# Expert tiles placed between the tiles of a state-space mixer, with paired levels and the rows finished at the end

## Chip, core and metric

The kernel runs on one core of a Trainium2 chip. Its engines work in parallel, each through its own queue in order: TensorE (PE, with weight loads as PEld), VectorE (DVE), ScalarE (ACT), GpSimd (POOL) and SyncE (SP, which only issues transfers here). The metric is the device time of one execution in microseconds. All data are fp32.

## The reference

The input x has 2 x 1024 tokens of 256 features. Both branches read its layer norm:

```python
xn = _layernorm(x, axis=-1)
s = _L0_attn_ref(xn, ...)            # mixer: 64 heads of 8, state 128
g = _silu(_L0_ffn_ref(xn, ...))      # 8 experts of width 512, one per token (argmax)
x = x + s * g
```

The mixer projects xn to a gate (512), to x, B and C (512 + 128 + 128) and to dt (64), runs a causal convolution of four taps and a silu over x, B and C, and then the recurrence over time: a token's output is the sum over earlier tokens of its sequence of (C_t . B_s) x decay(s to t) x dt_s x_s. The result, times silu(gate), is normalized by its root mean square over 512 columns and projected to 256. The expert branch sends each token to one expert: silu(xn Wg) * (xn Wu), then Wd, times the routing probability.

## The kernel before

Tokens lie in 16 tiles of 128, eight per sequence, in four groups of four tiles for the convolution. Three stages follow one another.

**Start.** Loads, layer norm, transposes of xn, the routing. The tokens are sorted by expert: POOL scatters xn to x_by_expert in DRAM, 23 tiles of 128 rows, each of one expert. Group 0's convolution (ten blocks of 128 channels x 512 tokens: six of x, B and C, four of the gate) runs meanwhile.

**Mixer.** schedule() writes one list of steps and every engine walks it. Within a tile of 128 tokens the recurrence is cut into seven levels: at level l the tokens whose bit l is 1 take from those in the same block of 2^(l+1) whose bit l is 0. Steps of tile t: "pair" (for two tiles: sums of the decays by constant 0/1 matrices on PE, L801 and L804, exponentials on ACT), "head" (C.B on PE, L810; transposes of x, L815; on DVE the masked products GM and, at L1150, the level-0 weights W1), on POOL sources(t) (L485 to L506: seven scalings of x by slot, one per level and one for the state), "turn" (L820: decays along time for all levels; transposes L825 to L829), "mid" (PE: six levels of four 64-column matmuls, L838, the old state L851, the new one L858; DVE: a scale and an add per level, then the state and the gate product), "norm" (a square on ACT) and "tail" (projection, L867, and the row's sum of squares, L871). While tile t is in its mid step, head and turn of tile t+1 and two or three convolution blocks of the next group (L790, for tiles 0 to 11; taps L1100 and silu L1119 on DVE) stand around it. carry(q), the first three columns of a group, is done by DVE.

PE writes into two rings of PSUM banks: three "A" banks (pair, head, turn, tail) that ACT empties, and five "D" banks (head, convolution, mid) that DVE empties. PE may be at most three, or five, chunks ahead. SP writes each tile's output rows to DRAM.

**Experts.** After the last tile 23 expert tiles run on their own pairs of banks: transposes (L892), gate and up (L904, 16 matmuls), down (L914). Eight weight slots lie in the space of the mixer's tiles; the first four are loaded from tile 12 on, the rest afterwards. For each expert tile POOL gathers the mixer's rows of these tokens, computes the inverse norm, and scatters the finished rows to final_rows; SP copies these to the output at the very end.

## Time and profile before

| | |
|---|---|
| median of 3 runs | 531.93 us (529.46 to 534.98) |
| profiled execution, its own time | 530.6 us |
| its span, first to last instruction | 528.8 us |
| busy in the span: PE, PEld, DVE, ACT, POOL | 449.9, 370.7, 374.2, 171.3, 286.9 us |
| mean granted clock of PE | 0.912 |
| DRAM traffic | 65.81 MB, mean 124 GB/s |

The span and what lies around it make the profiled execution's time. Matmuls are pipelined: a row's busy time overlaps that of the next, so the cost of one is read from start to start. A matmul of fp32 shows as two instructions. A granted clock of 1.00 is 2.4 GHz, 0.50 is 1.2 GHz. Lines such as L940 are helpers that many operations share.

### The profile page before, as it was taken

To read this page: it belongs to the slowest core of one execution; us is meant where nothing else is said; L and a number is where in the kernel's file an instruction comes from. 1 tells how busy PE (TensorE), PEld (TensorE's weight loads), DVE (VectorE), ACT (ScalarE), POOL (GpSimd) and SP (SyncE) were. 2 spreads that over 40 slices of the span, in tenths; PEclk is the share of its full clock that TensorE was granted. 3 is DMA by queue.
4 is the path that set the end of the run, shared out by engine and by line. 5 is a ranking of instruction groups with operands and counts; after the bars stand their busy time and mean duration, and the time that the engine had idled before them with its cause. 6 is when DMAs were issued, how large, how long until landed. Compare 5 with 4: busy or idle time off the path is not lost.

```text
span 528.8 us, 7903 instructions
## 1 busy us (share of the span) xinstructions
PE 449.9 (85%) x2730; PEld 370.7 (70%) x2730; DVE 374.2 (71%) x827; ACT 171.3 (32%) x378; POOL 286.9 (54%) x267
## 2 busy tenths in 40 slices
PE   1785587979999989997989999997969888999970
PEld 1672245566877777966667799986859878998960
DVE  5317789999989999869999898992325444544550
ACT  2631743233334332351423423211313222332320
POOL 3101749685678558764549689970224434443450
PEclk9858689788999979997969999997989999999995
DMA  8996210000000000000000000393999999997224
GB/s 279 290 171 81 101 50 2 1 0 11 11 1 11 12 0 12 11 20 1 1 0 12 12 12 10 77 377 110 369 334 311 308 341 343 349 374 264 62 80 169
DMA packets 43264, 65.81 MB, mean 124 GB/s; under 512 B 3700, under 2 KB 28280, under 8 KB 43032
## 3 DMA queue, kind: packets, MB, share of 16 engines
q1 hardware_dynamic: 39512, 54.13, 33.4%
...
## 4 chain that ended last, share of the span: by engine, by line
PE 52%; DVE 21%; DMA 13%; issue 5%; ACT 4%; SPq 3%; POOLq 0%; POOL 0%; DVEq 0%; ACTq 0%
PE BANK L838 11%; DMA ARENA<-x_by_expert 11%; DVE ARENA L1100 7%; DVE ARENA L940 7%; PE BANK L790 7%; PE BANK L904 7%; PE BANK L867 5%; PE BANK L914 4%; PE BANK L851 3%; PE BANK L764 2%; PE BANK L858 2%; PE BANK L820 2%; PE BANK L871 2%; PE BANK L801 2%; SPq L381 1%
## 5 line engine op out<-in xcount | busy, mean ns | idle before, releaser
L503 POOL TENSOR_TENSOR ARENA<-ARENA 128x512 f32<-128x512 f32 x112 | 142.8, 1311 | 5.6 <-issue 4.4
L838 PEld LDWEIGHTS BANK<-ARENA 128*128 128x128 f32 x768 | 91.9, 199 | 12.8 <-DVE ARENA L1119 7.6
L838 PE MATMUL BANK<-ARENA 128*128 128x64 f32 x768 | 92.2, 281 | 7.1 <-DVE ARENA L1119 7.1
L790 PE MATMUL BANK<-ARENA,W_MAIN 128*128 128x512 f32 x160 | 79.1, 644 | 12.7 <-DVE ARENA L1119 11.5
L904 PEld LDWEIGHTS BANK<-ARENA 128*128 128x128 f32 x736 | 87.2, 195 | 3.3 <-issue 2.3
L904 PE MATMUL BANK<-ARENA 128*128 128x128 f32 x736 | 87.7, 278 | 1.6 <-ACT ARENA L727 1.1
L790 PEld LDWEIGHTS BANK<-ARENA,W_MAIN 128*128 128x128 f32 x160 | 31.6, 208 | 50.2 <-issue 29.4
L562 POOL DMA_INDIRECT final_rows<-ARENA x23 | 24.2, 1052 | 65.3 <-DVE ARENA L1274 65.3
L940 DVE TENSOR_TENSOR ARENA<-ARENA 128x256 f32<-128x256 f32 (+9 forms) x79 | 57.9, 733 | 0.8
L1100 DVE SCALAR_TENSOR_TENSOR ARENA<-BANK,CONVC,ARENA 128x511 f32<-128x511 f32 (+2 forms) x72 | 53.4, 746 | 6.0 <-ACT ARENA L637 4.1
L940 DVE TENSOR_TENSOR BANK<-BANK,ARENA 128x256 f32<-128x256 f32 (+1 forms) x112 | 52.4, 468 | 2.7
L940 DVE TENSOR_TENSOR ARENA<-ARENA,BANK 128x256 f32<-128x256 f32 (+1 forms) x112 | 50.5, 450 | 0.6
L914 PE MATMUL BANK<-ARENA 128*128 128x256 f32 x184 | 44.4, 387 | 0.0
L518 POOL TENSOR_TENSOR ARENA<-ARENA 128x512 f32<-128x512 f32 x16 | 20.4, 1278 | 44.2 <-ACT ARENA L681 44.2
L1265 DVE SCALAR_TENSOR_TENSOR ARENA<-ARENA,BANK 128x256 f32<-128x256 f32 x23 | 9.7, 422 | 44.6 <-ACT ARENA L733 44.6
L549 POOL DMA_INDIRECT ARENA<-mixer_rows,ARENA x23 | 22.2, 965 | 34.2 <-DVE ARENA L1247 34.2
L676 ACT ACTIVATE ARENA<-BANK 128x512 f32<-128x512 f32 x16 | 9.6, 597 | 86.2 <-PE BANK L820 86.1
L914 PEld LDWEIGHTS BANK<-ARENA 128*128 128x128 f32 x184 | 34.3, 196 | 4.0
L1244 DVE SCALAR_TENSOR_TENSOR ARENA<-ARENA 128x512 f32<-128x512 f32 x23 | 15.9, 692 | 29.6 <-ACT ARENA L722 29.6
...
L867 PE MATMUL BANK<-W_OUT,ARENA 128*128 128x256 f32 x128 | 32.1, 396 | 1.9 <-DVE ARENA L940 1.9
L609 ACT ACTIVATE BANK<-ARENA 128x512 f32<-128x512 f32 x24 | 14.4, 601 | 59.3 <-DVE ARENA L940 33.3
(127 smaller groups left out, 688.9 us busy)
## 6 DMA issues: line engine op xcount, KB each, us to landing
ARENA<-in_w_gate SPq DMA_DIRECT2D x23, 512.0 KB, 4.9
ARENA<-in_w_up SPq DMA_DIRECT2D x23, 512.0 KB, 6.0
ARENA<-in_w_down SPq DMA_DIRECT2D x23, 512.0 KB, 8.3
...
mixer_rows<-ARENA SPq DMA_DIRECT2D x16, 128.5 KB, 2.0
ARENA<-in_x SPq DMA_DIRECT2D x4, 512.0 KB, 5.4
...
out_dram<-final_rows SPq DMA_DIRECT2D x4, 512.0 KB, 5.9
```

The source lines that it names most:

```text
L503: nc.gpsimd.tensor_tensor(out=XS[par][:, slot, :].rearrange("p (a h) -> p a h", a=HD), in0=E2[par][:, slot, :].unsqueeze(1).to_broadcast([ ...
L518: nc.gpsimd.tensor_tensor(out=Y[par], in0=XBC[q % 2][:, 0:HB, cols_of(t)], in1=ETS[par].unsqueeze(1).to_broadcast([P, HB, P]), op=ALU.mult ...
L549: pool.indirect_dma_start(out=ZG[k % FXN], out_offset=None, in_=o_dram, in_offset=bass.IndirectOffsetOnAxis(ap=TOKENS[:, k:k + 1], axis=0) ...
L562: pool.indirect_dma_start(out=z_dram, out_offset=bass.IndirectOffsetOnAxis(ap=TOKENS[:, k:k + 1], axis=0), in_=FY[k % 2], in_offset=None). ...
L790: ins = nc.tensor.matmul(bank[:, :], lhsT=W_MAIN[:, k, i * P:(i + 1) * P], rhs=XNT[:, k, t * GW:(t + 1) * GW], start=(k == 0), stop=(k == ...
L838: ins = nc.tensor.matmul(bank[:, at:at + 64], lhsT=XS[par][:, lev - 1, blk * P:(blk + 1) * P], rhs=odd(GM[par][:, lev - 1, :], lev), start ...
L867: nc.tensor.matmul(bank[:, 0:DM], lhsT=HG[par][:, blk, :], rhs=W_OUT[:, blk, :], start=(blk == 0), stop=(blk == HB - 1))
L904: ins = nc.tensor.matmul(bank[:, f * P:(f + 1) * P], lhsT=WEXP[:, k % WSLOTS, at + j * DFF + f * P:at + j * DFF + (f + 1) * P], rhs=FXT[pa ...
L914: ins = nc.tensor.matmul(BX[par][:, DM:2 * DM], lhsT=FH[k % 3][:, j * P:(j + 1) * P], rhs=WEXP[:, k % WSLOTS, at:at + DM], start=(j == 0), ...
L940: return nc.vector.tensor_tensor(out=out, in0=a, in1=b, op=op)
L1100: ins = nc.vector.scalar_tensor_tensor(out=acc[:, off:], in0=bank[:, 0:GW - off], scalar=CONVC[:, blk, j:j + 1], in1=acc[:, off:], op0=ALU ...
L1244: nc.vector.scalar_tensor_tensor(out=FG[par], in0=FT[par], scalar=1.0, in1=FG[par], op0=ALU.add, op1=ALU.mult).then_inc(fa_ready, 1)
```

## The change

Expert work moves into the mixer's list of steps. A unit k is: gate product of expert tile k-2 and its scatter ("fy"), gate and up of tile k ("gu"), transposes of k+1 ("tx"), down of k-1 ("dn"). Tiles 0 to 9 hold two units, one ahead of the mid step and one between turn and tail; tiles 10 to 14 hold one. Expert work uses the same two rings of banks: two D chunks for gu, an A chunk for tx and for dn. There are two weight slots instead of eight. Units no longer wait for the mixer's rows: the scatter writes only the expert's gate to gate_rows, and the rows of tiles 0 to 11 are loaded, multiplied and added in three blocks near the end ("fin"), those of tiles 12 to 15 one by one ("last").

The levels are paired: levels 2j and 2j+1 share one matmul of 128 columns per block of channels, with 64 source rows of each, and level 6 is done alone with 64 source rows; level 0 becomes one of them and W1 goes. This needs the source rows of x and dt in sorted order: "head" writes x to XS and SP's sort_rows sends it to DRAM (source_rows) and back by six loads of 64 rows. ACT sorts B and C once per group ("sort"), and head has three more matmuls. The decays along time move from turn to pair (L820 before), where ACT spreads their exponentials. carry moves to POOL.

```diff
-WSLOTS = 8
+WSLOTS = 2
...
+UNITS = [2] * 10 + [1] * 5
...
+def expert_unit(k):
+    steps = [("tx", 0, 0)] * (k == 0)
+    if k > 1:
+        steps.append(("fy", k - 2, 0))
+    if k < NT:
+        steps.append(("gu", k, 0))
+    if k + 1 < NT:
+        steps.append(("tx", k + 1, 0))
+    if 0 < k <= NT:
+        steps.append(("dn", k - 1, 0))
+    return steps
...
+            def sort_rows(t):
+                par = t % 2
+                sp.wait_ge(a_moved, a_of("head", t))
+                sp.dma_start(xr_dram[t], XS[par][:, SUF, :]).then_inc(rows_out, 16)
+                sp.wait_ge(rows_out, 16 * (t + 1))
+                for j in range(PAIRS):
+                    if t > 1:
+                        sp.wait_ge(d_moved, d_of("mid", t - 2, 1 + j))
+                    for half in range(2):
+                        rows = xr_dram[t].rearrange("(q o m) c -> q o m c", o=2, m=1 << 2 * j + half)[:, 0, :, :]
+                        sp.dma_start(XS[par][half * 64:half * 64 + 64, j, :], rows).then_inc(rows_in[par][j], 16)
...
+                if kind == "gu" and t + WSLOTS < NT:
+                    sp.wait_ge(d_written, d_of("gu", t, 1))
+                    load_gate_up(t + WSLOTS)
+                if kind == "dn":
+                    if t + WSLOTS < NT:
+                        sp.wait_ge(a_written, a_of("dn", t))
+                        load_down(t + WSLOTS)
+                    if t + FXN < NT:
+                        sp.wait_ge(d_moved, d_of("gu", t, 1))
+                        load_rows(t + FXN)
...
+                    pool.wait_ge(d_moved, d_of("mid", t - 2))
+                scaled(slice(0, 64), TOP, SUF)
+                for j in range(PAIRS):
+                    pool.wait_ge(rows_in[par][j], 32 * (t // 2 + 1))
                     nc.gpsimd.tensor_tensor(
-                        out=XS[par][:, slot, :].rearrange("p (a h) -> p a h", a=HD),
-                        in0=E2[par][:, slot, :].unsqueeze(1).to_broadcast([P, HD, HEADS]),
-                        in1=XT[par].rearrange("p (a h) -> p a h", a=HD), op=ALU.mult).then_inc(x_scaled, 1)
+                        out=E2[par][:, j, :], in0=E[:, j, par, :], in1=XS[par][:, j, DIN:],
+                        op=ALU.mult).then_inc(e2_ready, 1)
+                    pool.wait_ge(e2_ready, 4 * t + 2 + j)
+                    scaled(slice(0, P), j, j)
+                pool.wait_ge(x_scaled, t * XSLOTS + 1)
+                scaled(slice(0, P), SUF, SUF)
+            def carry(q):
+                if q > QB:
+                    pool.wait_ge(taps_done, nth_acc(q - QB, BLOCKS - 1))
...
+                if kind == "fy":
...
+                    pool.wait_ge(fy_made, t + 1)
+                    pool.indirect_dma_start(
+                        out=g_dram, out_offset=bass.IndirectOffsetOnAxis(ap=TOKENS[:, t:t + 1], axis=0),
+                        in_=FY[par], in_offset=None).then_inc(g_scattered[par], 16)
...
+                    def spread(columns, source):
+                        for c in range(2):
+                            for r in range(2):
+                                ins = nc.scalar.activation(ET[(t + c) % 4][r * HEADS:(r + 1) * HEADS, columns],
+                                                           source[c * HEADS:(c + 1) * HEADS, :], ACT.Exp)
+                        ins.then_inc(a_moved, 1)
+                    spread(slice(0, 64), bank[:, 2 * P:2 * P + 64])
+                    act.wait_ge(a_written, a + 3)
...
+                if kind == "sort":
+                    q = t
...
+                    act.wait_ge(d_moved, conv_of(q, HB + 1 + HB))
+                    if q > 0:
+                        act.wait_ge(d_written, d_of("head", q * GT - 1))
+                    for w in range(2):
+                        for lev in range(2 * PAIRS):
+                            at = lev % 2 * 64
+                            ins = nc.scalar.activation(
+                                BC[:, w, lev // 2, :, at:at + 64].rearrange("p c (q m) -> p c q m", m=1 << lev),
+                                bit(XBC[q % 2][:, HB + w, :].rearrange("p (c n) -> p c n", c=GT), lev, w), ACT.Copy)
+                    ins.then_inc(bc_sorted, 1)
...
+                    for j in range(PAIRS):
+                        nc.tensor.matmul(bank[:, j * P:(j + 1) * P], lhsT=BC[:, 0, j, t % GT, :],
+                                         rhs=BC[:, 1, j, t % GT, :], start=True, stop=True)
...
-                    nc.tensor.matmul(bank[:, :], lhsT=DAR[t // 2 % 2][:, par, :, :].rearrange("p r h -> p (r h)"),
-                                     rhs=CONST[:, C_REACH:C_REACH + 4, :].rearrange("p m t -> p (m t)"),
-                                     start=True, stop=True).then_inc(a_written, 1)
-                    bank = bank_a(a + 1)
                     nc.tensor.transpose(bank[:, 0:P], XBC[q % 2][:, HB, cols_of(t)], ident())
-                    pe.wait_ge(w1_ready, t + 1)
-                    nc.tensor.transpose(bank[:, P:2 * P], W1[par], ident())
                     pe.wait_ge(w0_ready, t + 1)
-                    nc.tensor.transpose(bank[:, 2 * P:3 * P], W0[par], ident()).then_inc(a_written, 1)
+                    nc.tensor.transpose(bank[:, P:2 * P], W0[par], ident()).then_inc(a_written, 1)
...
-                    for lev in range(1, LEVELS):
-                        if lev % 2 == 1:
-                            bank = bank_d(d + lev // 2)
-                        pe.wait_ge(x_scaled, t * XSLOTS + lev)
...
+                    for j in range(PAIRS):
+                        bank = bank_d(d + 1 + j)
+                        pe.wait_ge(x_scaled, t * XSLOTS + 2 + j)
                         for blk in range(HB):
-                            at = ((lev - 1) % 2) * HB * 64 + blk * 64
-                            ins = nc.tensor.matmul(bank[:, at:at + 64], lhsT=XS[par][:, lev - 1, blk * P:(blk + 1) * P],
-                                                   rhs=odd(GM[par][:, lev - 1, :], lev), start=True, stop=True)
-                        if lev % 2 == 0:
-                            ins.then_inc(d_written, 1)
+                            ins = nc.tensor.matmul(bank[:, blk * P:(blk + 1) * P],
+                                                   lhsT=XS[par][:, j, blk * P:(blk + 1) * P],
+                                                   rhs=GM[par][:, j, :], start=True, stop=True)
+                        ins.then_inc(d_written, 1)
...
+                if kind == "fin":
+                    dve.wait_ge(fin_loaded[t], 16 * 3)
...
+                    for c in range(GT):
+                        of = t * GT + c
+                        ins = nc.vector.scalar_tensor_tensor(out=ZG[t][:, c, :], in0=ZO[t][:, c, :], scalar=RNORM[:, of:of + 1],
+                                                             in1=ZG[t][:, c, :], op0=ALU.mult, op1=ALU.mult)
+                    ins.then_inc(fin_chain, 1)
+                    dve.wait_ge(fin_chain, t + 1)
+                    tt(ZX[t], ZX[t], ZG[t], ALU.add).then_inc(fin_made, 1)
+                if kind == "last":
```

**PE, tile 2**, from its convolution blocks on. Before (L790 convolution, L838 levels, L851 and L858 state, L820 to L829 turn, L867 and L871 tail of tile 1):

```order
L810 MATMUL BANK<-ARENA 128x128
L815 MATMUL BANK<-CONST,ARENA 128x128 x4
L790 MATMUL BANK<-ARENA,W_MAIN 128x512 x6
L838 MATMUL BANK<-ARENA 128x64 x24
L851 MATMUL BANK<-ARENA 128x128 x4
L858 MATMUL BANK<-ARENA 128x512
L820 MATMUL BANK<-CONST,ARENA 128x512
L825 MATMUL BANK<-CONST,ARENA 128x128
L827 MATMUL BANK<-CONST,ARENA 128x128
L829 MATMUL BANK<-CONST,ARENA 128x128
L867 MATMUL BANK<-W_OUT,ARENA 128x256 x4
L871 MATMUL BANK<-CONST,ARENA 128x1 x4
```

Now (L899 convolution, L1009 gate and up, L998 transposes of the next expert tile, L1019 down, L948 top level, L957 paired levels, L970 and L977 state, L939 and L941 turn):

```order
L899 MATMUL BANK<-ARENA,W_MAIN 128x512 x6
L1009 MATMUL BANK<-ARENA 128x128 x16
L998 MATMUL BANK<-CONST,ARENA 128x128 x2
L1019 MATMUL BANK<-ARENA 128x256 x4
L948 MATMUL BANK<-ARENA 128x64 x4
L957 MATMUL BANK<-ARENA 128x128 x12
L970 MATMUL BANK<-ARENA 128x128 x4
L977 MATMUL BANK<-ARENA 128x512
L939 MATMUL BANK<-CONST,ARENA 128x128
L941 MATMUL BANK<-CONST,ARENA 128x128
L1009 MATMUL BANK<-ARENA 128x128 x16
L998 MATMUL BANK<-CONST,ARENA 128x128 x2
```

An expert unit stands before the mid step and another between the turn and the tail, which comes after these rows; the levels have 16 matmuls instead of 24, and the 512-wide L820 is gone from here.

**POOL, from the sources of tile 0 on.** Before (L503 scalings; L518 the skip term Y of tile 0, L526 the zero state, L492 exponentials of tile 1), the rows behind sources(0):

```order
L518 TENSOR_TENSOR ARENA<-ARENA 128x512
L526 TENSOR_TENSOR ARENA<-ZERO 128x512
L492 TENSOR_TENSOR ARENA<-ARENA,DT 128x448
L503 TENSOR_TENSOR ARENA<-ARENA 128x512 x7
L518 TENSOR_TENSOR ARENA<-ARENA 128x512
L529 TENSOR_TENSOR ARENA<-ARENA 128x512
```

Now, the last rows of sources(0), then those up to tile 0's state (L595 exponentials, L577 scalings, L614 and L617 carry of group 1, L643 Y, L651 the zero state):

```order
L595 TENSOR_TENSOR ARENA<-ARENA 128x64
L577 TENSOR_TENSOR ARENA<-ARENA 128x512
L595 TENSOR_TENSOR ARENA<-ARENA 128x64
L577 TENSOR_TENSOR ARENA<-ARENA 128x512 x2
L614 TENSOR_TENSOR ARENA<-ARENA,CONVC 128x18
L614 TENSOR_TENSOR ARENA<-ARENA,CONVC 128x6x2
L617 TENSOR_TENSOR ARENA<-ARENA 128x6x2
L614 TENSOR_TENSOR ARENA<-ARENA,CONVC 128x6
L617 TENSOR_TENSOR ARENA<-ARENA 128x6
L643 TENSOR_TENSOR ARENA<-ARENA 128x512
L651 TENSOR_TENSOR ARENA<-ZERO 128x512
```

The carry, which DVE's first block of group 1 waits for, now stands behind sources(0) on POOL, and so ahead of Y.

**SP, in the mixer.** Before, from the last of the zeroed slots to the first expert rows:

```order
L409 DMA x_by_expert<-ARENA 128x11x258
L410 DMA mixer_rows<-in_x 2048x256
L411 DMA mixer_rows<-ZERO 2x257
L412 DMA mixer_rows<-ZERO 2x256
L417 DMA mixer_rows<-ARENA 128x257 x13
L423 DMA ARENA<-x_by_expert 128x258 x4
```

Now, one expert unit and the head of tile 3 around it (L486 a tile's output rows, L462 and L469 sort_rows, L418 to L427 weights for the unit after next):

```order
L486 DMA mixer_rows<-ARENA 128x256
L462 DMA source_rows<-ARENA 128x576
L469 DMA ARENA<-source_rows 64x576
L469 DMA ARENA<-source_rows 64x1x576 x5
L418 TENSOR_LOAD EXPERT_OF
L418 ISA x2
L420 ISA
L420 DMA ARENA<-in_w_gate 128x2x512
L420 DMA ARENA<-in_w_up 128x2x512
L426 TENSOR_LOAD EXPERT_OF
L426 ISA x2
L427 ISA
L427 DMA ARENA<-in_w_down 128x4x256
```

SP walks the list of steps now: it waits for the store of the sorted rows before it issues their loads, and weight loads stand between one tile's sort and the next.

## Rows read from the trace of the kernel before

**Rows 1.** The page: its span, and the granted clock in 40 slices.

```profile
span 528.8 us, 7903 instructions
...
PEclk9858689788999979997969999997989999999995
```

**Rows 2.** Busy time by stage: stretch, length, busy us and instructions of each engine, clock, DMA share.

```profile
74.15:365.10 290.95, 271.58 (x1624) 217.01 (x1624) 263.38 (x514) 94.61 (x217) 205.15 (x160) 0.93 0.09 31
365.10:512.60 147.50, 133.10 (x966) 125.14 (x966) 66.19 (x180) 44.62 (x93) 57.07 (x66) 0.98 0.83 280
```

**Rows 3.** Timeline of PE in tiles 13 and 14: start, us, engine, line, count.

```profile
323.68 2.03 PE L801 MATMUL BANK<-ARENA,CONST 128*128 128x128 f32 x16
...
326.43 5.47 PE L838 MATMUL BANK<-ARENA 128*128 128x64 f32 x48
331.74 1.11 PE L851 MATMUL BANK<-ARENA 128*128 128x128 f32 x8
...
338.01 5.47 PE L838 MATMUL BANK<-ARENA 128*128 128x64 f32 x48
```

**Rows 4.** Timeline of PE in the expert stage.

```profile
487.09 3.73 PE L904 MATMUL BANK<-ARENA 128*128 128x128 f32 x32
490.66 0.38 PE L892 MATMUL BANK<-CONST,ARENA 128*128 128x128 f32 x2
...
492.61 3.73 PE L904 MATMUL BANK<-ARENA 128*128 128x128 f32 x32
```

**Rows 5.** Timeline of PE in a tile with convolution blocks; brackets: idle before.

```profile
176.62 5.32 PE L790 MATMUL BANK<-ARENA,W_MAIN 128*128 128x512 f32 x12
181.78 3.68 PE L838 MATMUL BANK<-ARENA 128*128 128x64 f32 x32
187.45 3.67 PE L838 MATMUL BANK<-ARENA 128*128 128x64 f32 x16 [1.99 <-DVE ARENA L1119]
190.92 2.02 PE L851 MATMUL BANK<-ARENA 128*128 128x128 f32 x8
```

**Rows 6.** Timeline of DVE in tile 13.

```profile
328.07 0.41 DVE L940 TENSOR_TENSOR ARENA<-ARENA 128x256 f32<-128x256 f32 x1
...
328.74 1.16 DVE L940 TENSOR_TENSOR ARENA<-ARENA 128x256 f32<-128x256 f32 x1
...
331.06 0.41 DVE L940 TENSOR_TENSOR ARENA<-ARENA,BANK 128x256 f32<-128x256 f32 x1
...
333.87 0.70 DVE L940 TENSOR_TENSOR BANK<-BANK,ARENA 128x512 f32<-128x512 f32 x1
```

**Rows 7.** Groups of equal instructions, DVE: count, busy us, mean ns, idle before.

```profile
L1100 DVE SCALAR_TENSOR_TENSOR ARENA<-BANK,CONVC,ARENA 128x511 f32<-128x511 f32 x24 | 17.8, 740 | 4.3 <-ACT ARENA L637 4.1 <-ACT ARENA L634 0.2
...
L1119 DVE SCALAR_TENSOR_TENSOR ARENA<-BANK,ARENA 128x512 f32<-128x512 f32 x24 | 16.4, 685 | 2.4 <-ACT BANK L609 2.0
...
L1269 DVE SCALAR_TENSOR_TENSOR ARENA<-ARENA 128x256 f32<-128x256 f32 x23 | 11.2, 486 | 2.6
```

**Rows 8.** The same, POOL.

```profile
L503 POOL TENSOR_TENSOR ARENA<-ARENA 128x512 f32<-128x512 f32 x112 | 142.8, 1311 | 5.6 <-issue 4.4
...
L562 POOL DMA_INDIRECT final_rows<-ARENA x23 | 24.2, 1052 | 65.3 <-DVE ARENA L1274 65.3
```

**Rows 9.** The same, ACT.

```profile
L676 ACT ACTIVATE ARENA<-BANK 128x512 f32<-128x512 f32 x16 | 9.6, 597 | 86.2 <-PE BANK L820 86.1
...
L586 ACT ACTIVATE ARENA<-BANK 128x256 f32<-128x256 f32 x16 | 5.4, 402 | 0.0
```

**Rows 10.** DMA issues: queue, count, KB each, median us to landing.

```profile
ARENA<-in_w_up SPq DMA_DIRECT2D x23, 512.0 KB, 6.0
...
mixer_rows<-ARENA SPq DMA_DIRECT2D x16, 128.5 KB, 2.0
```

**Rows 11.** Timeline of DVE before and at the end of tile 0's mid step.

```profile
71.21 0.69 DVE L1119 SCALAR_TENSOR_TENSOR ARENA<-BANK,ARENA 128x512 f32<-128x512 f32 x1
...
105.14 0.68 DVE L940 TENSOR_TENSOR ARENA<-ARENA 128x512 f32<-128x512 f32 x1
```

755 lines of the change are left out of this document (380 added, 375 removed).

## The prediction

> **What bounds the kernel now.** I read the stages first. The mixer takes 74.2 to 365.1 and the experts 365.1 to 512.6 [rows 2]. In the mixer stage PE and DVE are both busy about nine tenths of the time (271.6 and 263.4 of 291.0), while the DMA share is 0.09; in the expert stage it is the reverse, DMA 0.83, DVE at 66.2 of 147.5, POOL at 57.1. Two stages with different limits run one after the other, and each leaves idle what the other is short of. Then I looked for what sets the pace inside each.
>
> A mixer tile without convolution blocks starts its L838 group at 326.43 and the next tile's at 338.01: 11.58 us with no gap on PE and the clock at 1.00 [rows 1, 3]. Every second tile adds the pair step, 2.03 [rows 3] and one more matmul, about 2.1 from start to start. So 12.6 per tile. Three convolution blocks take 176.62 to 181.78, 1.72 a block [rows 5]; 30 blocks lie in the stage. PE's own work is then 16 x 12.6 + 30 x 1.72 = 253 of the 291. The other 38 are waits for DVE in the convolution tiles, and their echo: after PE stood still for 1.99 us at 185.5, waiting for L1119, sixteen L838 instructions took 3.67 us where forty-eight take 5.31 (326.43 to 331.74), and the eight L851 at 190.92 took 2.02 [rows 3, 5]. That is the lower of the clock's two levels, 1.2 instead of 2.4 GHz, from 187.5 to about 193, worth 3 us more; PEclk has it as the dips to 7 and 8 in the middle slices [rows 1].
>
> An expert tile at full clock takes 487.09 to 492.61, 5.52 us, with 32 L904 instructions in 3.57 (0.111 each) [rows 4]. 23 of them are 127 of the 147.5; the rest is mostly waiting for rows and weights.
>
> So PE holds 380 us of work in a stretch of 438, and it is the engine that a merged schedule would be left with.
>
> **The change, part by part: PE.** Levels: 48 instructions (5.31) become 24 of 128 columns at 0.111, 2.68, and eight for the top level with 64 weight rows. No row has 64-row weights; eight instructions cost between half and all of eight L838 instructions (0.111 each), 0.44 to 0.88. I take 0.88, since only the row count differs from that row. The Trainium skill ("TensorE: Matmul & The Clock Gate", section LDWEIGHTS) says a load's time goes by its columns and not its rows, which would give the 0.88 too; no row here shows it. That is -1.75 a tile. Head: three more 128 x 128 matmuls, six instructions, +0.67. Turn: loses a 512-wide matmul (two instructions at 0.43, like a block's [rows 5]) and one transpose (0.11), -0.97. Pair: six matmuls instead of nine, plus a 64-wide and a 512-wide one, 2.47 instead of 2.1, +0.19 a tile. Net -1.86: 10.77 a tile, 172 for 16. With 127 and 51.6, PE has 351 after 74.2. Tiles 0 to 9 cost 10.8 + 11.0 + 4.3 = 26.1 each.
>
> **DVE.** The mid step keeps five scales (0.70 for 512 columns, one of half the width), seven adds at 0.41, two 512-wide sums and the gate product: about 8.5 [rows 6]. Head 1.1 (one 512-wide product instead of 768, and W1 gone). Convolution per group 6 x (3 x 0.74 + 0.69) + 4 x 0.69 = 20.2, 5.1 a tile [rows 7]. An expert unit: two 512-wide operations at 0.69 and one of 256 at 0.49 [rows 7], with two tiny copies 2.2. About 20 per two-unit tile with softplus, below PE's 26.1. POOL: five scalings at 1.31 instead of seven, two more of that size, small ones and two scatters at 1.05 [rows 8]: some 13. ACT gains the twelve sort copies (0.40 each, 4.8 a group) and the spread of exponentials, but stays near 15 of 26 [rows 9].
>
> **The ring of five.** Merging pays only if PE need not wait for DVE. I walked tile 1's queues with these rows. PE reaches the mid step some 12 us into a tile without pair, DVE some 15; PE may run five D chunks ahead, and the second expert unit, the tail and the next head (about 8 us) stand behind the mid step. Each chunk came free before PE wanted it. In the seven tiles with a pair step, ACT spends 0.60 and two half-sized ones on the exponentials, then eight spreads (four of 512 columns at 0.60 [rows 9], four of 64 columns at perhaps 0.27: 3.5) before it can start the convolution, and DVE comes out 1.3 us too late: 9 us in all; the three sort tiles add about 1 each. Sum 12, bounds 0 and 40 (if each of these ten also loses 3 us to the lower clock, as after the 1.99 us gap).
>
> **The round trip through DRAM.** Sorted sources now cost a store and six loads. The nearest store landed in 2.0 us [rows 10], an issue takes about 0.4. So 5 to 8 us from head to first rows, then 1.6 a level on POOL. In two-unit tiles the rows are wanted 35 us after the head: hidden. Weights likewise: the load for unit k+2 is issued when unit k's matmuls end, lands in about 8 (6.0 for the slower half and the issue) [rows 10], and is wanted a tile later.
>
> **Where it isn't hidden: the start.** Silu of the C block ends at 71.9 [rows 11]. Then ACT sorts (4.8), two tanh (1.2), pair exponentials (4.6), head (0.9): 83.4, where DVE and POOL have nothing to do. Store landed 86 to 88 (the first weights, 3.5 MB, are ahead on the queue), rows from 90, three levels and the suffix on POOL until 96. Carry now stands on POOL behind those sources, and DVE's first tap of group 1 ends with a wait for it: five small operations, between 0.3 and 0.6 each if I go down from the 1.31 of 512 columns, so 98.5. Only then come DVE's second block, two silus, the first expert's products (to 104) and mid 0. PE, in its ring, ends mid 0 at 107. Bounds 97.5 (no wait but the round trip) and 112. In the kernel before DVE closed this tile's mid step at 105.8 [rows 11]; now it is 115.
>
> **The end.** Tiles 13 to 15 have hardly any expert work (12.5, 10.8 and 10.8 on PE), POOL needs 11 a tile and writes Y behind the sources: DVE's mid 15 ends 15 us after PE's tile 14. Then three finishes (4 x 0.49 + 1.4 = 3.4 each), four last rows (0.9 each) and a store (2.4): 31. Bounds 25 (POOL in time) and 33.
>
> **Sum.** 107 + (351 - 18 already done - 11 for tile 15 = 322) + 12 + 31 = 472, against the span of 528.8. The profiled execution took 530.6, 1.8 more than its span, and lies 1.3 below the median of 531.93. So **474**.
>
> **Rivals.** (A) *DVE sets the pace.* If PE must wait out each mid step, it loses 8.5 - 5.4 = 3.1 a tile, 15 times 46: 520. For it: the 1.99 us gap [rows 5]. Against: DVE has 6 us of slack a tile. A DVE operation that took 0.41 at 328.07 took 1.16 at 328.74, with POOL at work [rows 6]; the gate product, two expert products and a softplus have that form now, +3 a tile, leaving 3 of slack. The Trainium skill ("SBUF — State Buffer", SBUF: two separate sides) has GpSimd and a VectorE operation with two SBUF inputs exclude each other for a whole instruction; by that rule the carry and the products would wait too, and the trace agrees with 1.16 against 0.41. (B) *The clock, slower than before.* If PE stands 2 us in every tile and the clock then falls, each of the 16 loses 2 + 3, 80 in all in place of 12: 542. From 4.4 us a tile on (12 + 58) the gain is gone. For it: all dips of the mixer stage follow such gaps. Against: in tiles where PE was the bound the clock was 1.00. (C) *The start hides.* No carry wait, no pair stalls, POOL in time: 97.5 + 322 + 25 + 1.8 = 446.
>
> **Numbers.** Forecast 0.72, C 0.08, A 0.12, B 0.08. Range 448 to 512: from C's edge up to start 112, stalls 40, end 33 together (322 + 185 + 2 = 509); it leaves out most of A and B. One per cent is about what a measurement of this kernel can tell from no change. Faster by over 1% takes the forecast, C and nearly all of A (0.90), within 1% a mild B (0.03), slower the rest of B (0.07).
>
> **What would show it.** Right: no stage with DMA share near 0.8 for long, PE without gaps and clock 1.00 from tile 2 on, 26 us from one tile's suffix matmul to the next in tiles 2 to 9, DVE waiting near 98 for the carry on POOL, and 30 us of DVE, POOL and DMA after PE's tile 14. Wrong: PE's longest waits on DVE's mid sums (A); PEclk of 5 to 8 in the middle slices (B); PE waiting for weights or sorted rows after tile 1; an instruction of the levels costing more than 0.12.

## The result and the profile after

| | median, us | range | ratio to before (95% interval) |
|---|---|---|---|
| before | 530.94 | 529.46 to 534.98 | 1 |
| after | 489.38 | 488.57 to 490.02 | 0.9205 (0.9149 to 0.9261) |
| forecast | 474 | 448 to 512 | |

The change makes the kernel 8% faster. The median before is now that of four executions. The time lies in the range, 15 us above the point. The profiled execution took 490.0 us, its span 488.2; the forecast's sum for the span was 472, so 16 us are to be found.

The page's slices (40 of 12.2 us, in tenths) answer to [rows 1]:

```profile
PE   0779376609999999999999999999989999998862
DVE  4504975244598483769598664649687666667578
PEclk9999669757999999999999999999999999999785
DMA  8940126622464555776575563856575624313695
```

From the tenth slice on PE is at eight or nine tenths until the last two, and from the eleventh on the clock does not dip until the last three; the DMA share is spread over the whole stretch. What stands out is the ninth slice (98 to 110 us), with PE at 0. The windows by stage (columns as in [rows 2]) say the same:

```profile
74.20:121.60 47.40, 27.06 (x134) 20.71 (x134) 18.93 (x40) 18.16 (x47) 18.40 (x26) 0.75 0.46 153
121.60:441.00 319.40, 314.20 (x2069) 263.99 (x2068) 219.09 (x447) 144.08 (x362) 152.51 (x164) 1.00 0.56 168
441.00:461.00 20.00, 16.55 (x94) 13.57 (x93) 12.57 (x28) 3.27 (x10) 15.06 (x17) 0.83 0.44 130
461.00:488.20 27.20, 14.36 (x80) 12.54 (x80) 20.53 (x41) 2.87 (x8) 7.67 (x9) 0.73 0.84 275
```

From the end of tile 0's mid step to just before that of tile 13 PE works 314.2 of 319.4 us at full clock. So the merged stage takes the time that was forecast, and the miss lies ahead of it and behind it.

**The start.** PE's timeline (start, us, engine, line, operation, tiles, shapes, count, and in brackets the idle time before it and what ended it) from the first expert unit to mid 0:

```profile
93.04 0.38 PE L998 MATMUL BANK<-CONST,ARENA 128*128 128x128 f32 x2
109.32 6.50 PE L1009 MATMUL BANK<-ARENA 128*128 128x128 f32 x32 [15.89 <-ACT ARENA L818]
115.65 0.38 PE L998 MATMUL BANK<-CONST,ARENA 128*128 128x128 f32 x2
115.97 1.10 PE L948 MATMUL BANK<-ARENA 64*128 64x64 f32 x8
117.00 2.94 PE L957 MATMUL BANK<-ARENA 128*128 128x128 f32 x24
```

PE stands still for 15.89 us ahead of the first gate and up products (L1009), which then are busy for 6.50 us where the thirty-two of [rows 4] had 3.73: the granted clock is 0.55 from 109.3 to 115.6, near its lower level. Mid 0 ends at 121.6. What it waited for is on ACT, and what ACT waited for on DVE and POOL; three timelines, ACT, DVE, POOL:

```profile
105.61 0.60 ACT L700 ACTIVATE BANK<-ARENA 128x512 f32<-128x512 f32 x1 [11.59 <-DVE ARENA L1042]
108.36 0.60 ACT L700 ACTIVATE BANK<-ARENA 128x512 f32<-128x512 f32 x1 [2.15 <-DVE ARENA L1042]
108.90 0.37 ACT L818 ACTIVATE ARENA<-BANK 128x256 f32<-128x256 f32 x1
```

```profile
92.34 2.32 DVE L1187 SCALAR_TENSOR_TENSOR ARENA<-BANK,CONVC,ARENA 128x511 f32<-128x511 f32 x3 [3.86 <-ACT ARENA L725]
104.44 1.14 DVE L1042 TENSOR_TENSOR ARENA<-ARENA 128x3 f32<-128x3 f32 x1 [9.79 <-POOL ARENA L617]
```

```profile
93.55 0.32 POOL L595 TENSOR_TENSOR ARENA<-ARENA 128x64 f32<-128x64 f32 x1 [7.14 <-DMA ARENA<-source_rows]
...
100.25 0.32 POOL L595 TENSOR_TENSOR ARENA<-ARENA 128x64 f32<-128x64 f32 x1 [3.37 <-DMA ARENA<-source_rows]
...
103.09 0.40 POOL L614 TENSOR_TENSOR ARENA<-ARENA,CONVC 128x18 f32<-128x18 f32 x2
...
104.14 0.20 POOL L617 TENSOR_TENSOR ARENA<-ARENA 128x6 f32<-128x6 f32 x1
104.29 1.27 POOL L643 TENSOR_TENSOR ARENA<-ARENA 128x512 f32<-128x512 f32 x1
```

Read from below: the third pair of sorted rows reaches POOL at 100.25, its carry (L614, L617) stands behind it and ends at 104.3, DVE's three-column sum (L1042), which closes its first block of group 1, waits 9.79 us for that, ACT's tanh of the convolution (L700) waits 11.59 for DVE, and the copy of the first expert rows (tx 0, L818), whose transposes PE had done at 93.4, stands behind the second tanh in ACT's order.

**The end.** POOL's timeline of the sources of tile 14, whose mid step PE reaches 13 us after that tile's head (433.62 to 446.61; for tile 2 it is 40). The third pair is the last L595:

```profile
443.65 0.32 POOL L595 TENSOR_TENSOR ARENA<-ARENA 128x64 f32<-128x64 f32 x1 [1.68 <-DMA ARENA<-source_rows]
...
445.69 0.32 POOL L595 TENSOR_TENSOR ARENA<-ARENA 128x64 f32<-128x64 f32 x1 [0.38 <-DMA ARENA<-source_rows]
...
450.08 0.32 POOL L595 TENSOR_TENSOR ARENA<-ARENA 128x64 f32<-128x64 f32 x1 [2.22 <-DMA ARENA<-source_rows]
```

and PE's behind it:

```profile
451.89 1.16 PE L957 MATMUL BANK<-ARENA 128*128 128x128 f32 x8 [2.19 <-POOL ARENA L577]
...
456.02 2.07 PE L977 MATMUL BANK<-ARENA 128*128 128x512 f32 x2 [1.26 <-DVE ARENA L1042]
```

Without an expert unit to hide in, the round trip through DRAM shows: POOL waits 4.3 us for rows, PE waits for POOL, and L977 takes twice its 1.02 us as the clock falls (granted 0.61 from 455 to 461).

The forecast's sum against the trace, in stretches of PE up to the first instruction of tile 15's mid step (461.6):

| stretch | forecast | measured | difference |
|---|---|---|---|
| to the end of mid 0 | 107 | 121.6 | +14.6 |
| to the end of mid 13 (442.4), stalls among it | 321 | 320.8 | -0.2 |
| tile 14, from there to 461.6 | 13 | 19.2 | +6.2 |
| behind it | 31 | 26.6 | -4.4 |
| span | 472 | 488.2 | +16.2 |

(The forecast had 334 for the second and third together; 13 is the work in the third at the full clock's durations.) The start is the miss; at the end two errors largely cancel. Of the first row, 1.6 us were there when tile 0's head ended on ACT (85.0, forecast 83.4).

### The profile page after: what moved, and what is told of

The parts are those of the page before. It is cut to its first block and busy times, and to the rows that moved or that the text cites. A ratio compares the mean times of both kernels' runs of the same rounds, so it can differ in the third digit from the quotient of the medians.

```text
span 488.2 us, 7643 instructions
## 1 busy us (share of the span) xinstructions
PE 417.5 (86%) x2506; PEld 340.5 (70%) x2506; DVE 310.7 (64%) x675; ACT 197.9 (41%) x490; POOL 215.8 (44%) x252
## 5 line engine op out<-in xcount | busy, mean ns | idle before, releaser
L577 POOL TENSOR_TENSOR ARENA<-ARENA 128x512 f32<-128x512 f32 (+1 forms) x80 | 105.1, 1323 | 7.8 <-ACT ARENA L782 2.8
L1009 PEld LDWEIGHTS BANK<-ARENA 128*128 128x128 f32 x736 | 87.6, 197 | 22.7 <-ACT ARENA L818 16.1
L1009 PE MATMUL BANK<-ARENA 128*128 128x128 f32 x736 | 89.1, 280 | 16.5 <-ACT ARENA L818 15.9
L629 POOL DMA_INDIRECT gate_rows<-ARENA x23 | 23.0, 998 | 155.8 <-DVE ARENA L1307 67.5
L899 PE MATMUL BANK<-ARENA,W_MAIN 128*128 128x512 f32 x160 | 80.5, 655 | 11.4 <-DVE ARENA L1206 11.4
L1042 DVE TENSOR_TENSOR ARENA<-ARENA,BANK 128x256 f32<-128x256 f32 (+1 forms) x128 | 57.5, 449 | 17.0 <-POOL ARENA L643 11.9
L899 PEld LDWEIGHTS BANK<-ARENA,W_MAIN 128*128 128x128 f32 x160 | 32.6, 213 | 49.4 <-issue 33.9
L1042 DVE TENSOR_TENSOR BANK<-BANK,ARENA 128x512 f32<-128x512 f32 (+1 forms) x80 | 50.6, 639 | 16.2 <-PE BANK L948 11.4
L957 PE MATMUL BANK<-ARENA 128*128 128x128 f32 x384 | 47.4, 280 | 2.8 <-POOL ARENA L577 2.2
L957 PEld LDWEIGHTS BANK<-ARENA 128*128 128x128 f32 x384 | 44.2, 192 | 4.1 <-issue 2.4
L1019 PE MATMUL BANK<-ARENA 128*128 128x256 f32 x184 | 43.7, 379 | 0.0
L700 ACT ACTIVATE BANK<-ARENA 128x512 f32<-128x512 f32 x24 | 14.4, 601 | 55.9 <-DVE ARENA L1042 31.0
L1019 PEld LDWEIGHTS BANK<-ARENA 128*128 128x128 f32 x184 | 33.1, 190 | 3.8
L1042 DVE TENSOR_TENSOR ARENA<-ARENA 128x512 f32<-128x512 f32 (+13 forms) x50 | 26.0, 520 | 10.6 <-POOL ARENA L617 9.8
L986 PEld LDWEIGHTS BANK<-W_OUT,ARENA 128*128 128x128 f32 x128 | 25.4, 203 | 6.9 <-issue 3.4
L595 POOL TENSOR_TENSOR ARENA<-ARENA 128x64 f32<-128x64 f32 x48 | 16.5, 344 | 29.6 <-DMA ARENA<-source_rows 29.5
L1042 DVE TENSOR_TENSOR ARENA<-BANK,ARENA 128x512 f32<-128x512 f32 x39 | 26.8, 688 | 4.1 <-PE BANK L1009 2.4
```

Source lines behind the costliest of these rows:

```text
L577: nc.gpsimd.tensor_tensor(out=XS[par][rows, out_slot, 0:DIN].rearrange("p (a h) -> p a h", a=HD), in0=E2[par][rows, out_slot, :].unsqueeze ...
L595: nc.gpsimd.tensor_tensor(out=E2[par][:, j, :], in0=E[:, j, par, :], in1=XS[par][:, j, DIN:], op=ALU.mult).then_inc(e2_ready, 1)
L629: pool.indirect_dma_start(out=g_dram, out_offset=bass.IndirectOffsetOnAxis(ap=TOKENS[:, t:t + 1], axis=0), in_=FY[par], in_offset=None).th ...
L700: nc.scalar.activation(bank[:, :], XBC[q % 2][:, blk, :], ACT.Tanh).then_inc(tanh_done, 1)
L899: ins = nc.tensor.matmul(bank[:, :], lhsT=W_MAIN[:, k, i * P:(i + 1) * P], rhs=XNT[:, k, t * GW:(t + 1) * GW], start=(k == 0), stop=(k == ...
L957: ins = nc.tensor.matmul(bank[:, blk * P:(blk + 1) * P], lhsT=XS[par][:, j, blk * P:(blk + 1) * P], rhs=GM[par][:, j, :], start=True, stop ...
```

## Experiments

All times are medians, against runs of the kernel before on the same chip; the ratio is to those. The fourth column is the start of tile 0's suffix matmul on PE (L977 in the changed kernel, the last of the mid step's two state products), us into the span of the profiled execution; mid 0 ends 1 to 2 us behind it. The profiled executions differ in the start by up to 2.8 us ahead of what the edits touch: the first store of sorted rows is issued at 82.2 to 85.0 us, latest in the changed kernel. So the last column counts the same instruction from that store.

| kernel | us | ratio (95% interval) | suffix matmul 0 | behind the store |
|---|---|---|---|---|
| changed | 489.38 | 0.9205 (0.9149 to 0.9261) | 120.7 | 35.6 |
| tx 0 early | 482.26 | 0.9077 (0.9032 to 0.9121) | 112.2 | 29.9 |
| carry first | 478.31 | 0.8992 (0.8954 to 0.9030) | 108.7 | 25.0 |
| both | 477.32 | 0.8978 (0.8937 to 0.9020) | 105.1 | 22.2 |
| both, rows ahead of weights | 477.51 | 0.8990 (0.8945 to 0.9034) | 105.5 | 21.3 |
| banks 4 and 4 | 502.04 | 0.9444 (0.9407 to 0.9480) | 119.1 | 35.5 |
| both, units late | 481.45 | 0.9051 (0.9019 to 0.9082) | 104.8 | 22.4 |
| both, Y first | 472.82 | 0.8878 (0.8841 to 0.8915) | 102.7 | 18.8 |
| both, rows spread | 471.38 | 0.8865 (0.8831 to 0.8899) | 103.3 | 20.0 |
| experts last | 512.70 | 0.9621 (0.9578 to 0.9665) | 111.1 | 27.6 |
| all four | 469.06 | 0.8814 (0.8781 to 0.8848) | 100.7 | 16.7 |
| all four, early loads | 474.34 | 0.8904 (0.8873 to 0.8936) | 101.3 | 17.2 |
| Y first in tile 0 alone | 467.06 | 0.8774 (0.8730 to 0.8817) | 100.0 | 16.8 |

### The order at the start: three kernels

The theory was that two places in an order, not work, cost the start. One kernel moves tx 0:

```diff
-    steps = [("tx", 0, 0)] * (k == 0)
+    steps = []
...
-        ("flush", 0, ORDER[-1]), ("pair", 0, 0), ("head", 0, 0), ("turn", 0, 0)]
+        ("flush", 0, ORDER[-1]), ("pair", 0, 0), ("head", 0, 0), ("turn", 0, 0), ("tx", 0, 0)]
```

> Only the order changes: the transpose and copy of expert unit 0's rows (tx 0) stand right behind turn 0, ahead of tile 0's convolution, so that PE's first expert matmuls no longer wait for a copy that stands behind the convolution's tanh on ACT. Theory (the order at the start cost the 15 us): the wait of 15.89 us ahead of L1009 goes, gu 0 runs from about 93.4 to 98 and leaves mid 0 behind it; mid 0 still needs DVE's silus (108.25 to 109.7 in the changed kernel), since they free its second and third bank, so it ends at about 113 instead of 121.6: 481 us. Rival (the time comes back): a later tile takes up the gain, because weights or rows set the pace there: 487 to 490.

One moves the carry:

```diff
                 if kind == "head" and t == 0:
+                    pool.wait_ge(acc_made, nth_acc(0, BLOCKS - 1))
+                    carry(1)
                     sources(0)
-                if kind == "conv" and t % QB and i == HB:
+                if kind == "conv" and t % QB and t > 1 and i == HB:
```

> Only the order on POOL changes: the carry of group 1 (five small operations, 1.2 us) stands ahead of tile 0's sources, where POOL has nothing to do, instead of behind them. Theory: DVE's wait of 9.79 us for it goes; the second block's taps end near 97.8 and tx 0's copy near 99, so gu 0 runs 99 to 105.5 (at the clock's lower level still) and mid 0 ends near 112: 480 us. Rival (the round trip through DRAM alone sets mid 0): the sources are ready at 103 as before, PE was not held by the carry, and the time stays within 2 us of 489.

And one does both:

> Both reorderings together. Theory: gu 0 from 93.4 to 98, all silus and the first expert's products by 101, so that mid 0 waits for the sources alone (third pair at 100.25, suffix scaled at 103.1) and ends at 104.5 to 106: 473 us, the 474 of the forecast. Each alone takes half of the 16, so they add up; if they only cut one and the same wait twice, both together are worth little more than the better one alone: 479.

Measured: 482.3, 478.3 and 477.3. Each alone takes most of what both take together: they cut one chain at two places, and do not add up (7.1 + 11.1 against 12.1). So both together stay nearer to the 479 that was expected if they cut the same wait than to 473; the last us, from the second to the third, is not clear of the scatter. In the second PE still waits 5.04 us ahead of gu 0, which takes 6.76 at the lower clock:

```profile
97.04 6.76 PE L1011 MATMUL BANK<-ARENA 128*128 128x128 f32 x32 [5.04 <-ACT ARENA L820]
```

In the third, PE's timeline reads

```profile
90.79 3.73 PE L1011 MATMUL BANK<-ARENA 128*128 128x128 f32 x32
94.36 0.38 PE L1000 MATMUL BANK<-CONST,ARENA 128*128 128x128 f32 x2
94.67 1.10 PE L950 MATMUL BANK<-ARENA 64*128 64x64 f32 x8
96.00 2.05 PE L959 MATMUL BANK<-ARENA 128*128 128x128 f32 x16 [0.22 <-DVE ARENA L1208]
99.81 1.13 PE L959 MATMUL BANK<-ARENA 128*128 128x128 f32 x8 [1.76 <-POOL ARENA L577]
103.25 2.04 PE L972 MATMUL BANK<-ARENA 128*128 128x128 f32 x8 [2.32 <-POOL ARENA L653]
```

The lines are two further on than in the changed kernel. The wait of 15.89 is gone, gu 0 runs at full clock, and mid 0 ends at 107.0 (its suffix matmul starts at 105.09 and takes 1.91 at the lower clock). That this is the forecast's very number is partly luck: this execution's store was issued 2.2 us earlier than the changed kernel's, and its sorted rows still came later than forecast. The wait that is left stands on POOL: 1.76 for the third pair of rows, 2.32 for the zero state (L653), which is queued behind the sources and Y. Of the 14.6 us that mid 0 gained, 2.2 are that earlier store; the medians differ by 12.1.

### The rows ahead of the second unit's weights

On top of both reorderings ("beside both" from here on), SP issues unit 1's weights behind tile 0's store and row loads:

```diff
-            for k in range(WSLOTS):
+            for k in range(FXN):
                 load_rows(k)
-                load_gate_up(k)
-                load_down(k)
-            for k in range(WSLOTS, FXN):
-                load_rows(k)
+            load_gate_up(0)
+            load_down(0)
             for s in STEPS[FIRST:]:
                 sp_step(*s)
+                if s[:2] == ("head", 0):
+                    load_gate_up(1)
+                    load_down(1)
```

> Both reorderings, and the weights of expert unit 1 (1.6 MB) are issued behind the store and the six loads of tile 0's sorted rows instead of ahead of them. Theory (what is left of the start is the round trip under the weights): the store lands about 2 us after its issue instead of 5, the third pair of rows comes near 95 instead of 100.25, mid 0 ends near 101, and unit 1's weights, issued near 92, are there by 101: 469 us. Rival (the round trip is latency, not load): rows come at the same time as before and the time equals that of both reorderings alone, 473; or unit 1 now waits for its weights and it is 3 us worse.

The rival held: 477.5, no gain. Half of the theory was right: the store now lands in 2.1 us (issued 84.21, loads from 86.32) instead of 5.0. But the third pair reached POOL at 98.50, behind a wait of 5.15, against 98.00; counted from the store's issue that is 14.3 us instead of 15.1. Here unit 1's weights, issued from 91.21 on, share the engines with its tail. That this load is also slow by itself shows in the DMA share of the changed kernel in the last stretch before POOL gets it (window, columns as above; the last three are clock, DMA share, GB/s):

```profile
96.50:100.00 3.50, 0.00 (x0) 0.00 (x0) 0.00 (x0) 0.00 (x0) 0.38 (x1) 0.70 0.14 55
```

All weights have landed by then, and what is left keeps a seventh of the engines busy, about two of 16, at 55 GB/s. Tile 1's store, issued at 93.67 behind the loads, lands only at 100.9. This is what it looks like when a level-5 load, whose source is two contiguous pieces of 32 rows, runs on two engines, and everything behind it on these two waits. The Trainium skill ("DMA: Bandwidth & Descriptors", section Why a DMA increments its semaphore by 16 and not by 1) gives the rule: the number of engines is the largest up to 16 that divides the slowest dimension (of a size above 1) of both sides, here 2 and 64. The trace agrees with its 2: 0.14 of 16 engines is 2.2. The forecast had not weighed it.

### Rows spread

Beside both, the third pair comes as four transfers of 16 rows and two of 32:

```diff
+                        m = 1 << 2 * j + half
+                        if j < PAIRS - 1:
...
+                        else:
+                            for q in range(64 // m):
+                                at = half * 64 + q * m
+                                sp.dma_start(XS[par][at:at + m, j, :], rows[q]).then_inc(rows_in[par][j], 16)
```

> Both reorderings at the start (477.3 us), and the third pair of sorted rows of each tile (levels 4 and 5) is loaded by six transfers of 16 or 32 rows instead of two of 64. In the trace the DMA share falls to 0.1 of the 16 engines, at 50 GB/s, while the last of these loads runs, as if level 5 (two pieces of 74 KB in DRAM) ran on two engines. Theory (one engine to each contiguous piece; smaller transfers are spread over more): the third pair comes at 95 instead of 98.0 at the start, the waits of 2.0 and 2.5 us for it in the last tiles go, and the DMA share while it runs is well above 0.1: 472 to 473. Rival (the tail is latency, or a transfer of 32 rows goes to the same engines): the share stays at 0.1, the third pair comes no earlier and, with 2.4 us more of issuing per tile, the time is 477 to 479.

471.4, 6 us less than both alone. The third pair reaches POOL at 96.40 instead of 98.00 (13.1 us behind the store's issue instead of 15.1), tile 1's store lands 2.3 us after its issue (94.87 to 97.14), and POOL's waits for rows fall from 31.2 us in all to 14.3. In windows of 1 us, of both and of this one, the tail of the loads reads (first both, then this one)

```profile
95.00:96.00 1.00, 0.78 (x7) 0.64 (x7) 0.91 (x3) 0.62 (x2) 0.00 (x0) 1.00 0.16 62
96.00:97.00 1.00, 1.00 (x9) 1.00 (x10) 0.98 (x4) 0.77 (x2) 0.00 (x0) 1.00 0.13 53
97.00:98.00 1.00, 1.00 (x10) 0.86 (x8) 0.90 (x2) 0.00 (x0) 0.00 (x0) 1.00 0.12 46
```

```profile
95.00:96.00 1.00, 0.96 (x8) 0.82 (x8) 0.93 (x4) 0.00 (x0) 0.26 (x1) 1.00 0.63 205
96.00:97.00 1.00, 0.27 (x2) 0.27 (x3) 0.93 (x3) 0.89 (x2) 0.52 (x2) 1.00 0.58 228
97.00:98.00 1.00, 1.00 (x11) 1.00 (x11) 1.00 (x4) 0.51 (x2) 1.00 (x1) 1.00 0.02 8
```

The second of these holds tile 1's store too, so its share is not the loads' alone; what shows is that the tail at an eighth of the engines is gone. Of the gain 2.6 us are there by tile 13's suffix matmul; from that to tile 15's it takes 24.4 us instead of 27.3.

### Y first

Beside both, POOL makes Y and the zero state ahead of the sources in tile 0, and Y behind the top level's scaling in tiles 14 and 15 (start_of holds what POOL did at mid: Y, and by default the scaled state too):

```diff
+            Y_FIRST = (14, 15)
...
+                    start_of(0)
                     sources(0)
...
                 scaled(slice(0, 64), TOP, SUF)
+                if t in Y_FIRST:
+                    start_of(t, False)
```

> Both reorderings at the start (477.3 us), and on POOL the product that starts Y stands ahead of the waits for sorted rows: in tile 0 (with the zero state) ahead of the sources, in tiles 14 and 15 behind the top level's scaling. Nothing is added or left out. Theory: at the start PE's 2.32 us wait for the zero state and DVE's 3.06 for Y go, mid 0 ends at 104.7 instead of 107.0; at the end DVE's waits of 6.26 and 2.89 us for Y go, and DVE then follows PE, which follows the rows, for some 3 us less: 472 in all. Rival (the last tiles are held by the rows alone): only the start's 2 us are gained, 475.

472.8: mid 0's suffix matmul starts 2.4 us earlier and takes 1.02 instead of 1.91, so the start was right. At the end tiles 13 to 15 take 28.0 us instead of 27.3, since Y waits for the tail of two tiles before (POOL stands still for 4.05 and 3.32 us), and what follows tile 15's suffix matmul becomes 2.0 shorter (18.5 for 20.4). So the end gained 1.2 us and not 3, between theory and rival.

### The ring

The changed kernel with its banks split evenly:

```diff
-RING_A, RING_D = 3, 5
+RING_A, RING_D = 4, 4
```

> The changed kernel with one number pair altered: the eight banks are split 4 and 4 instead of 3 for the short chunks and 5 for those that DVE empties. It tests the forecast's step on the ring of five. Theory (five is just enough, as walked through in the forecast): with four, PE must wait in each mid step until DVE has emptied one bank more, about 1.5 to 2 us a tile in some 14 tiles, and the clock may fall behind some of these waits: 505 us (500 to 540) against the changed kernel's 489. Rival (DVE's 6 us of slack in a two-unit tile absorb it): within 3 us of 489.

502.0 (+12.7): the theory, with the price near its lower end. Over the same 2076 PE instructions PE takes 334.5 us instead of 320.8 and stands still for 12.2 instead of 5.2; the rest, 6.7, is in instructions that take longer, for a reason that no run shows. The clock hardly fell (first the changed kernel, then this one):

```profile
121.60:442.40 320.80, 315.60 (x2076) 264.87 (x2075) 220.03 (x450) 144.08 (x362) 153.47 (x164) 1.00 0.56 168
120.00:454.50 334.50, 322.34 (x2076) 267.87 (x2075) 219.13 (x450) 145.04 (x362) 153.41 (x164) 0.99 0.52 162
```

Four banks are too few, and five leave PE little to wait for; a tile loses 1 us, not 2.

### Experts last

The changed kernel with the merging undone:

```diff
-UNITS = [2] * 10 + [1] * 5
+UNITS = [0] * 14 + [25]
```

> The changed kernel with the expert units moved out of the mixer tiles: none in tiles 0 to 13, all 25 in tile 14 (one ahead of its mid step, 24 behind). Paired levels, sorted rows and the new end stay. It tells what the merging is worth against the rest of the change. Theory (the forecast's: the paired levels alone leave the two stages one after the other, and DVE sets the pace of tiles with convolution, near 16 us for 12 of them and 12 for the others, 240 in all; the experts then take 25 times 6 to 7): mid 0 ends near 106 as no expert stands ahead of it, tile 14 near 340, the experts 160 more, the end 25: 525 (510 to 540), no gain on the kernel before. Rival (most of the gain is the work that PE lost, 30 us, and merging only moves waits): 500 or less.

512.7, between the two and inside the theory's range. The windows (mixer tiles, experts, end):

```profile
112.00:348.40 236.40, 218.00 (x1255) 169.32 (x1254) 184.97 (x363) 110.42 (x284) 142.11 (x154) 0.95 0.24 77
348.40:486.00 137.60, 129.24 (x949) 121.47 (x947) 48.04 (x120) 41.04 (x91) 28.03 (x31) 0.99 0.87 282
486.00:513.70 27.70, 11.09 (x76) 9.98 (x75) 19.49 (x38) 2.87 (x8) 4.92 (x6) 0.78 0.89 289
```

The mixer's tiles to 14 took 236, near the theory's 340 less 106; the 24 units between the suffix matmuls of tiles 14 and 15 (347.4 and 490.8) took 6.0 each, tile 15's mid step among them, 143 instead of 160, at a DMA share of 0.87. So the paired levels and the rest are worth 20 us of the gain (0.962); no run parts the levels from the moved decays and the new end. The merging is worth 23, in spite of some 8 us that it costs at the start (35.6 against 27.6 behind the store), since here no expert stands ahead of mid 0.

### Units late

Beside both, tiles 0 to 4 have one unit and 5 to 14 two:

```diff
-UNITS = [2] * 10 + [1] * 5
+UNITS = [1] * 5 + [2] * 10
```

> Both reorderings at the start (477.3 us), and the expert units stand one per tile in tiles 0 to 4 and two per tile in tiles 5 to 14, the other way round. PE's work is the same; only the last tiles have expert work again, over which the round trip of the sorted rows can hide. Theory (the end is held by POOL and the rows: POOL waited 2.5, 3.3, 2.0 and 0.9 us for them in tiles 13 to 15): tile 13 and 14 stay on PE's pace and 4 to 5 us of the end go: 472 to 473. Rival (the early tiles are too short with one unit: 20.6 us of PE against some 18 of DVE and 1.3 of pair stall, and rows that must arrive in that time): PE gets gaps in tiles 0 to 4 and the time is 477 to 482.

481.5, 4 us worse, as the rival said, and its reason is in the trace: with one unit a tile PE reaches tile 1's levels before DVE has emptied the bank that they need. It stands still for 2.40 us, waiting for DVE's silu, and the 24 instructions behind the wait take 5.49 instead of 2.94:

```profile
126.34 5.49 PE L959 MATMUL BANK<-ARENA 128*128 128x128 f32 x24 [2.40 <-DVE ARENA L1208]
```

That is 5 us. Tile 13's suffix matmul came at 425.1, only 2.6 us earlier than with both alone, though one gate and up and two downs less stood ahead of it (3.6 + 2 x 1.8 us). This work then lies in the end, which takes 7.0 us longer from there. The last unit's scatter left POOL at 451.85, and the loads for the finish, which wait for it, were issued from 455.0 instead of 445.4; each of DVE's three finishes waited for them:

```profile
462.07 1.67 DVE L1328 SCALAR_TENSOR_TENSOR ARENA<-ARENA,RNORM 128x256 f32<-128x256 f32 x4 [0.33 <-DMA ARENA<-mixer_rows]
...
466.59 1.67 DVE L1328 SCALAR_TENSOR_TENSOR ARENA<-ARENA,RNORM 128x256 f32<-128x256 f32 x4 [1.59 <-DMA ARENA<-mixer_rows]
```

Tile 15 also still waited for its rows (PE stands still for 1.86 us behind POOL), since the units of tile 14 are the two that only drain: 30.3 us from tile 13's suffix matmul to tile 15's, instead of 27.3.

### All together

> The four things that each gained: tx 0 and the carry early, Y and the zero state ahead of the waits for rows in tiles 0, 14 and 15, and the third pair of rows in six transfers. Theory (they take away different pieces of the same two places, start and end): mid 0 ends near 101, as the third pair comes near 95 and nothing else stands behind it; at the end tile 14 and 15 go at PE's pace: 466 (464 to 468). Rival (Y first and spread rows cut the same wait): 470 to 471, no better than the better one.

469.1, between theory and rival. Mid 0 ended at 101.7, as expected; tiles 14 and 15, at 26.2 us, had lost most of what spreading had gained there (24.4). What follows tile 15's suffix matmul had become about as much shorter, 18.3 us for 20.4. The early loads were no help:

```diff
-              ("tail", LAST + 1): [("rn", 1, 0), *(("load", g, 0) for g in range(FIN + 1))],
-              ("mid", LAST + 3): [("fin", 0, 0), ("fin", 1, 0)],
+              ("tail", LAST + 1): [("rn", 1, 0), ("early", 1, 0), *(("load", g, 0) for g in range(FIN + 1))],
+              ("tail", LAST): [("early", 0, 0), ("early", 2, 0)],
+              ("mid", LAST + 2): [("fin", 0, 0)],
+              ("mid", LAST + 3): [("fin", 1, 0)],
...
```

> As the one with all four, and x and the mixer's rows for the finish are loaded in tiles 13 and 14, as soon as their buffers are free, ahead of the gate rows; the finish of the first four tiles stands behind DVE's mid 14 instead of mid 15. Theory (at the end DVE has mid 15, three finishes of 2.9 and four last rows of 0.9 in a row, with idle time ahead of mid 15): one finish less behind mid 15, 2 to 3 us less: 463.5. Rival (the end is held by the chain square, tail 15, inverse norm, last row, or the gate rows land too late and mid 15 is pushed back): the same time or up to 2 us more.

474.3: the rival's second reason, at 5 us instead of its 2. DVE's timeline shows it:

```profile
450.95 1.67 DVE L1353 SCALAR_TENSOR_TENSOR ARENA<-ARENA,RNORM 128x256 f32<-128x256 f32 x4 [9.98 <-DMA ARENA<-gate_rows]
```

The finish came ahead of mid 15 and waited 9.98 us for gate rows, whose loads stood on SP behind tile 15's row loads, and these behind the early loads (issued at 431.0 with all four, at 438.2 here). DVE's waiting instruction held mid 15. The last kernel puts Y back in tiles 14 and 15:

```diff
-            Y_FIRST = (14, 15)
+            Y_FIRST = ()
```

> As the one with all four (469.06 us), but Y stands ahead of the waits for rows in tile 0 alone, and behind the sources again in tiles 14 and 15. In the run with all four the suffix matmuls of tiles 13 to 15 lay 26.2 us apart, with spread rows alone 24.4, since Y first waits for the tail of two tiles before and now delays rows that are already there. Theory (with spread rows the last tiles want Y behind the sources): mid 0 ends at 101.5 as there, the last two tiles take 24.4: 467.2. Rival (the end settles at the same place whichever comes first, as DVE has to finish both): 469.

467.06: 0.8774 (0.8730 to 0.8817) of before, some 22 us under the changed kernel. The suffix matmuls of tiles 13 to 15 lie 24.0 us apart, as the theory had it. But what follows grows back to 20.4, so that from tile 13's suffix matmul to the end it takes 44.5 us here and 44.5 with all four: the rival, that the end settles at the same place, is what the traces show. The 2 us between the medians are not clear of the scatter (466.1 to 469.0 against 467.8 to 471.0), and 0.8 of the 1.2 us by which the profiled spans differ are in the first store already. In the last tiles Y's place makes no difference that these runs show, once the rows are spread.

## Why the prediction was right, and where it was not

The mechanism holds: in the merged stage PE is busy for 98% of the time, at full clock. The 15 us above the point are the start (+14.6) and tile 14 (+6.2), less 4.4 by which the end was overpriced.

- **PE as the bound, 26.1 us a two-unit tile.** Right. From the suffix matmul of tile 1 to that of tile 5 it is 147.88 to 254.91, 26.8 a tile, with two pair steps and a sort among them, and the clock is 1.00. To tile 10 (391.15) it is 27.0.
- **The stalls, 12 us.** They were 5.2 in thirteen tiles. The pair step, sized at 1.3 in each of seven tiles, cost PE 1.1 once; the 64-column spreads on ACT, taken as 0.27, took 0.22. PE's own work was some 7 us more than counted, so the sum of both came out, by luck.
- **The top level.** Eight instructions with 64 weight rows took 1.04 us from start to start (276.77 to 277.81), above even the upper bound of 0.88, and at 0.13 each above the 0.12 that the forecast named as a sign of being wrong. Why they cost more than eight of 128 rows and columns (0.89, L970 to L977) is not shown. It is not the loads: these eight took 0.96 us, and the eight of the state products with 128 rows 0.97 (weight loads below). The Trainium skill ("TensorE: Matmul & The Clock Gate", section LDWEIGHTS) states that a load costs by its columns and not by its rows. The 0.96 against 0.97 agrees.

```profile
276.77 0.96 PEld L948 LDWEIGHTS BANK<-ARENA 64*128 64x128 f32 x8 [0.33 <-issue]
277.80 2.75 PEld L957 LDWEIGHTS BANK<-ARENA 128*128 128x128 f32 x24
280.48 0.97 PEld L970 LDWEIGHTS BANK<-ARENA 128*128 128x128 f32 x8
```

- **The start, 107.** This is the step that failed. The forecast had "PE, in its ring, ends mid 0 at 107", with DVE late for the carry and the first expert's products at 104. It had the wait for the carry, but this ended at 104.3 instead of 98.5: 1.6 us were there at the head, the rest is the third pair of rows (sources ended at 103.1 and not at 96). These are 5.8 of the 14.6 us. The other 8.8 are mostly what it left out: PE's gu 0 (6.3 us) is not ahead of that wait but behind it. Its rows are copied by ACT in program order, behind the tanh that waits for DVE. So gu 0's products did not fill the wait, they followed it, and at the lower clock. The three kernels on the order show it: from the first store to the suffix matmul it takes 35.6 us, with tx 0 moved 29.9, with the carry moved 25.0, with both 22.2.
- **The round trip, 5 to 8 us, hidden in two-unit tiles.** The store landed 5.0 us after its issue (85.03 to 90.01), where the forecast had it down at 86 to 88, and the first rows reached POOL 8.5 us after the head (93.55), just above the bounds. In the two-unit tiles behind tile 0 POOL waited for rows three times (2.54, 1.99 and 5.25 us) and PE for none of them. But the six loads were taken as alike. The last, on two engines, is the slow one, and in tiles 13 to 15 little covers it: +6.2 in tile 14, which the forecast counted at PE's own pace, and which is its own sign of being wrong, PE waiting for sorted rows after tile 1.
- **The end, 31.** It was 26.6. Finishes took 2.85, not 3.4, and mid 15 closed 12.5 us after tile 14, not 15.
- **Rival A, DVE at the pace.** Not so; DVE was busy 219 of 319. But the effect that spoke for it is in the rows: from tile 0's mid step to tile 13's, products with both inputs in SBUF took 0.886 us on average (13 of them, 512 columns), as many with one input in a bank 0.681.
- **Rival B, the clock.** Behind the start it fell only in the last three slices, behind PE's waits there.
- **Rival C, the start hides.** Not so: mid 0 ended 24 us after its 97.5. Only its pair stalls (1.1 us) and its end (26.6 for 25) came near.
